# Query and key projections of attention and of the expert mix as two rounded passes

**Trace summary.** How to read it: one execution, slowest core, us unless ns; L and a number is a source line. 1 busy time by engine, 2 the same in 40 slices (tenths; PEclk the granted TensorE clock), 3 DMA queues, 4 the chain that set the end, 5 groups by cost and what they waited for, 6 DMA issues and landing times. The chain is left out here.

```text
span 2140.2 us, 51742 instructions
## 1 busy us (share of the span) xinstructions
PE 1945.5 (91%) x19533; PEld 1358.7 (63%) x19533; DVE 1248.5 (58%) x2198; ACT 1019.2 (48%) x2532; POOL 816.8 (38%) x1525
## 2 busy tenths in 40 slices
PE   3999999999999977999977999999999999999983
PEld 1777777777777766777753555555556666665652
DVE  4566666565666535666642444444356777776885
ACT  1565555565555543344432444444445454544541
POOL 1344343434434320444451433343302333433456
PEclk7999999999999988999975999999999999999995
DMA  2000000000000001000000000000000000000000
GB/s 82 21 11 11 11 10 10 18 12 10 10 11 0 1 1 40 1 1 1 1 1 1 2 1 0 0 0 1 2 2 3 2 5 5 7 6 6 7 5 15
DMA packets 17202, 17.74 MB, mean 8 GB/s; under 512 B 11553, under 2 KB 13633, under 8 KB 17025
## 3 DMA queue, kind: packets, MB, share of 16 engines
q1 hardware_dynamic: 17024, 15.36, 2.4%
HBM read 13.26 MB, written 2.10 MB: 7 GB/s over the span
## 5 line engine op out<-in xcount | busy, mean ns | idle before, releaser
L466 PE MATMUL pc<-cv_h,cv_ws 128*128 128x512 f32 x2112 | 560.5, 411 | 9.9 <-POOL cv_h L342 9.8
L466 PEld LDWEIGHTS pc<-cv_h,cv_ws 128*128 128x128 f32 x2112 | 388.7, 192 | 110.1 <-issue 9.7
L2119 DVE TENSOR_REDUCE mx_mx<-mx_pS 128x8 f32<-128x1024 f32 x128 | 156.9, 1225 | 108.3 <-PE mx_pS L1823 77.9
L325 POOL CAST cv_h<-cv_h 128x508 fp32r<-128x508 f32 x64 | 39.0, 609 | 416.7 <-DVE cv_h L643 416.7
L846 PE MATMUL ml_p<-ml_z1s,ml_w2s 128*128 128x512 f32 x768 | 190.7, 399 | 0.0
L643 DVE SCALAR_TENSOR_TENSOR cv_h<-pa,cv_h 128x512 fp32r<-128x512 f32 x256 | 164.7, 684 | 40.0 <-ACT cv_h L531 40.0
L531 ACT ACTIVATE cv_h<-pa 128x512 fp32r<-128x512 f32 x256 | 138.0, 589 | 49.5 <-PE pa L420 32.5
L846 PEld LDWEIGHTS ml_p<-ml_z1s,ml_w2s 128*128 128x128 f32 x768 | 140.1, 188 | 30.4 <-issue 2.2
L545 ACT ACTIVATE tok<-pt 128x128 f32<-128x128 f32 x448 | 118.0, 281 | 80.0 <-PE pt L432 80.0
L1823 PE MATMUL mx_pS<-mx_kT,mx_qT 32*128 32x128 f32 x2048 | 152.0, 287 | 0.0
L1832 PE MATMUL mx_pS<-mx_qA,mx_kT 32*128 32x128 f32 x2048 | 151.0, 286 | 0.0
(11 more groups left out here) (268 smaller groups left out, 4168.0 us busy)
## 6 DMA issues: line engine op xcount, KB each, us to landing
cv_xw<-x SPq DMA_DIRECT2D x16, 512.0 KB, 3.3
out<-tok SPq DMA_DIRECT2D x16, 128.0 KB, 2.0
weights<-mlp_w SPq DMA_DIRECT2D x1, 1024.0 KB, 7.8
feat<-w SPq DMA_DIRECT2D x1, 512.0 KB, 6.2
feat<-w SPq DMA_DIRECT2D x2, 256.0 KB, 7.2
weights<-masks SPq DMA_DIRECT2D x1, 512.0 KB, 3.4
weights<-ffq SPq DMA_DIRECT2D x1, 320.0 KB, 4.0
weights<-mlp_w SPq DMA_DIRECT2D x1, 256.0 KB, 5.3
```

The source lines that it names most:

```text
L466: m = pe.matmul(pc[:, b, :], ws[:, a, first_tap[kind] + k, :], src[k][:, c], start=(at == 0), stop=(at == total - 1))
L2119: dve.tensor_reduce(mx[:, :, :].rearrange("p e (n c) -> p n e c", c=HP)[:, ns, :, DH], pS[:, ns, :].rearrange("p n (e t) -> p n e t", e=NE ...
```

**Timings so far.**

- time, median of 3 runs: 2137.05 us (2131.13 to 2140.59)
- profiled execution: time, span: 2142.11 us, 2140.2 us
- TensorE (PE) busy: 1945.5 us, 91% of the span
- VectorE (DVE) busy: 1248.5 us, 58%
- ScalarE (ACT) busy: 1019.2 us, 48%
- GpSimd (POOL) busy: 816.8 us, 38%
- mean granted TensorE clock: 0.947 of full speed

**Task.**

```python
# attention, x: (64, 128, 64) after a layer norm; Q, K: (8, 32, 64)
q = einsum('btd,hrd->bhtr', x, Q)
k = einsum('bud,hrd->bhur', x, K)
scores = einsum('bhtr,bhur->bhtu', q, k) / sqrt(d)
ctx = einsum('bhtu,bud->bhtd', softmax(scores), x)
out = einsum('bhtd,hde->bte', ctx, VO)
# mix: 4 heads (n) of 16 channels (d), 4 experts (e)
sx = einsum('bsh,ndh->bnsd', x, hl_w) + hl_b
pad = sx == 0
q = einsum('bnsd,neod->bneso', sx, wq)
k = einsum('bnsd,nod->bnso', sx, wk)
v = einsum('bnsd,nod->bnso', sx, wv)
scores = einsum('bnesd,bntd->bnest', q, k) * d ** 0.5 + causal
qkv = where(pad, 0, einsum('bnest,bntd->bnesd', softmax(scores), v))
# then the gates over the experts, a residual, layer norms, a small MLP and a last gate
```

**Change tried.** Values that feed the query and key projections are split into a rounded part and the rest, which stand on different partitions of one tile: in attention the rounded part on partitions 0 to 63 and the rest on 64 to 127; in the mix within each band of 32 partitions, 16 and 16. The weights are split as well (`wh` rounded, `wl` the rest). Each projection becomes two rounded matmuls into the same bank, one with `wh` and one with `wl`. In attention the transposed tile is made twice as tall, and VectorE subtracts to get the rest; in the mix GpSimd makes the split tile by two operations. The row of ones that went through the projections of the mix is now set by biases and constants. Several places in the pipeline of the mix move.

```diff
 # attention
-        xs = tmp("xs", [P, GB, D])
+        xs = tmp("xs", [P, GB, 2, D])
+        wh, wl = tmp("wh", [P, 4, P], F32R), tmp("wl", [D, 4, P], F32R)
-        xT = tmp("xT", [D, BANK])
+        xB = tmp("xB", [P, BANK], F32R)
-        PIECES = {(0, 1): 0, (1, 0): 1, (2, 0): 2, (2, 1): 3, (3, 0): 4}
+        PIECES = {(0, 1): 0, (1, 1): 1, (2, 0): 2, (2, 1): 3, (3, 0): 4}
+        def twice(g):
+            return group_of(g).unsqueeze(2).broadcast_to((P, GB, 2, D))
-                    pool.tensor_copy(xs[:, :, :], group_of(g + 1)).then_inc(s_xs, 1)
+                    pool.tensor_copy(xs[:, :, :, :], twice(g + 1)).then_inc(s_xs, 1)
-                        m = pe.transpose(pM[0:D, b * P:(b + 1) * P], xs[:, b, :], ident[:, :])
+                        m = pe.transpose(pM[:, b * P:(b + 1) * P], xs[:, b, :, :].rearrange("p a d -> p (a d)"), ident[:, :])
                     pe.wait_ge(s_qev, g * QP + k)
-                    m = pe.matmul(pM[:, :], wqk[:, k - 1, :], xT[:, :], start=True, stop=True)
+                    pe.wait_ge(s_low, g + 1)
+                    pe.matmul(pM[:, :], wh[:, k - 1, :], xB[:, :], start=True, stop=False)
+                    m = pe.matmul(pM[:, :], wl[:, k - 1, :], xB[0:D, :], start=False, stop=True)
+            dve.tensor_copy(wh[:, :, :], wqk[:, :, :]).then_inc(s_wh, 1)
+            dve.wait_ge(s_wh, 1)
+            dve.tensor_tensor(wl[:, :, :], wqk[0:D, :, :], wh[0:D, :, :].bitcast(F32), ALU.subtract).then_inc(s_wl, 1)
+            def low_parts(g):
+                dve.wait_ge(s_qev, g * QP + 1)
+                dve.tensor_tensor(xB[D:P, :], pM[D:P, :], xB[D:P, :].bitcast(F32), ALU.subtract).then_inc(s_low, 1)
+                if has(0) and r % GB == 1 and piece_at(it, r, 1) is not None:
+                    low_parts(it * 2 + r // GB + 1)
 # mix
-    LAG = 22
+    LAG = 23
-        PIECES = {(0, "a"): KX, (0, "b"): KSX, (0, "d"): KQ, (1, "a"): KQ + 1, (1, "d"): KQ + 2, (2, "a"): KQ + 3, (2, "d"): KK, (3, "d"): KV}
-        TOKEN = {(13, "b"): X1, (14, "b"): X2, (15, "a"): X3, (23, "b"): X4}
+        PIECES = {(0, "a"): KX, (0, "b"): KSX, (1, "b"): KQ, (1, "d"): KQ + 1, (2, "a"): KQ + 2, (2, "d"): KQ + 3, (3, "a"): KK, (3, "d"): KV}
+        TOKEN = {(13, "a"): X1, (14, "b"): X2, (15, "b"): X3, (24, "d"): X4}
-                    m = pe.matmul(pM[:, :], wqk[:, NE if k == KK else k - KQ, :], sxT[:, :], start=True, stop=True)
+                    i = NE if k == KK else k - KQ
+                    pe.wait_ge(s_sB, g + 1)
+                    pe.matmul(pM[:, :], wh[:, i, :], sB[:, :], start=True, stop=False)
+                    m = pe.matmul(pM[:, :], wl[:, i, :], sB[:, :], start=False, stop=True)
+        def parts(pool, g):
+            pool.wait_ge(s_qev, g * QP + KSX + 1)
+            pool.tensor_scalar(sh[:, :], sxT[:, :], low, None, ALU.mult).then_inc(s_sh, 1)
+            pool.wait_ge(s_sh, g + 1)
+            pool.tensor_tensor(sB[:, :], sh[:, :].bitcast(F32), sxT[:, :], ALU.add).then_inc(s_sB, 1)
             # GpSimd's body of a step
+                if has(0) and r % GB == 0 and piece_at(it, r, "a") is not None:
+                    parts(pool, g + 1)
                 late = group_at(it, r, has, 8)
                 if late:
                     mixture(*late)
...
             # VectorE's body of a step: links one step later
-                on(10, spread_of)
+                on(10, centred)
+                on(11, spread_of)
...
-                on(9, centred)
...
-                on(11, scaled)
+                on(12, scaled)
```

More of the change, by code:

```diff
@@ L75 @@
 POOLING = (("ident", P, (P,)), ("upto", P, (P,)), ("before", P, (P,)), ("iota", P, (TN + 1,)), ("n4", P, (2,)))
-LATER = (("wqk", TN, (4, P)), ("vo", P, (4, TN)), ("msel", P, (2, P)), ("masks", P, (8, P)), ("hlw", P, (2, P)),
-         ("hlb_col", P, (1,)), ("hlb", P, (TN,)), ("ffv", P, (P,)), ("ffq", P, (5, P)), ("selg", P, (4, 84)),
+LATER = (("wqk", P, (4, P)), ("vo", P, (4, TN)), ("msel", P, (2, P)), ("masks", P, (8, P)), ("hlw", P, (2, P)),
+         ("hlb_col", P, (1,)), ("rowc", P, (4,)), ("hlb", P, (TN,)), ("ffv", P, (P,)), ("ffq", P, (5, P)), ("selg", P, (4, 84)),
          ("gateb", P, (16,)), ("fc1", P, (P,)), ("fc1b", P, (1,)), ("fc2", P, (P,)), ("fc2b", 32, (2 * P,)),
@@ L1166 @@
 SecondNorm = namedtuple("SecondNorm", "summed square squared inverse scaled normalised s_w")
-FirstGroup = namedtuple("FirstGroup", "copies parts piece take constants")
+FirstGroup = namedtuple("FirstGroup", "copies parts piece take constants weights")
 def attn_phase(nc, sem, wts, xn, tok, block, banks, first):
@@ L1207, in attn_phase @@
         s_y, s_w, s_half, s_add = (sem("at_" + n) for n in ("y", "w", "half", "add"))
+        s_wh, s_wl, s_low = sem("at_wh"), sem("at_wl"), sem("at_low")
         s_n, s_nsq, s_nvar, s_nstd = (sem("at_" + n) for n in ("n", "nsq", "nvar", "nstd"))
-        PIECES = {(0, 1): 0, (1, 0): 1, (2, 0): 2, (2, 1): 3, (3, 0): 4}
+        PIECES = {(0, 1): 0, (1, 1): 1, (2, 0): 2, (2, 1): 3, (3, 0): 4}
         OPENING = {(NG * GB - 4, 1): 0, (NG * GB - 3, 0): 1, (NG * GB - 3, 1): 2, (NG * GB - 2, 0): 3, (NG * GB - 2, 1): 4,
@@ L1278, in _ @@
         def _(pool):
-            pool.tensor_copy(xs[:, :, :], group_of(0)).then_inc(s_xs, 1)
+            pool.tensor_copy(xs[:, :, :, :], twice(0)).then_inc(s_xs, 1)
             pool.tensor_copy(xv[0][:, :, :], group_of(0)).then_inc(s_xv, 1)
+            first.weights(pool)
             def body(it, r, has):
@@ L1328, in piece @@
                     for b in range(GB):
-                        m = pe.transpose(pM[0:D, b * P:(b + 1) * P], xs[:, b, :], ident[:, :])
+                        m = pe.transpose(pM[:, b * P:(b + 1) * P], xs[:, b, :, :].rearrange("p a d -> p (a d)"), ident[:, :])
                 else:
                     pe.wait_ge(s_qev, g * QP + k)
-                    m = pe.matmul(pM[:, :], wqk[:, k - 1, :], xT[:, :], start=True, stop=True)
+                    pe.wait_ge(s_low, g + 1)
+                    pe.matmul(pM[:, :], wh[:, k - 1, :], xB[:, :], start=True, stop=False)
+                    m = pe.matmul(pM[:, :], wl[:, k - 1, :], xB[0:D, :], start=False, stop=True)
                 m.then_inc(s_q, 1)
+            pe.wait_ge(s_wl, 1)
             for k in range(QP):
@@ L1410, in take @@
                 act.wait_ge(s_q, g * QP + (k + 1))
-                dst, src = (xT[:, :], pM[0:D, :]) if k == 0 else ((qT if k <= HG else kT)[gp][:, (k - 1) % HG, :], pM[:, :])
+                dst, src = (xB[:, :], pM[:, :]) if k == 0 else ((qT if k <= HG else kT)[gp][:, (k - 1) % HG, :], pM[:, :])
                 act.activation(dst, src, ACT.Copy).then_inc(s_qev, 1)
@@ L1453, in _ @@
             dve.memset(mhalf[:, :], -0.5).then_inc(s_prep, 1)
+            low_parts(0)
             first.constants(dve)
@@ L1487, in mix_phase @@
     WG = D + NH + NH * NE
-    LAG = 22
+    LAG = 23
+    PREP = 10
     SCALE = float(np.sqrt(DH))
-    LINKS, FL = 13, 3
+    LINKS, FL, DL = 10, 3, 3
     TP = 4
@@ L1505, in mix_phase @@
         fc1, fc1b, fc2, fc2b, fgate = (wts[n] for n in ("fc1", "fc1b", "fc2", "fc2b", "fgate"))
+        low, high, minus, top_row = (wts["rowc"][:, i:i + 1] for i in range(4))
+        wh, wl = (tmp(n, [P, NE + 1, P], F32R) for n in ("wh", "wl"))
+        sh, sB = (tmp(n, [P, BANK], F32R) for n in ("sh", "sB"))
         eye = tmp("eye", [P, P], BF16)
@@ L1541, in mix_phase @@
         pT, pO = pY[:, 0, :].rearrange("p (e t) -> p e t", e=NE), pY[:, 1, :]
-        s_prep, s_xs, s_q, s_qev = (sem("mx_" + n) for n in ("prep", "xs", "q", "qev"))
+        s_prep, s_xs, s_q, s_qev, s_wh, s_wl, s_sh, s_sB = (sem("mx_" + n) for n in ("prep", "xs", "q", "qev", "wh", "wl", "sh", "sB"))
         s_res, s_resid, s_msk = (sem("mx_" + n) for n in ("res", "resid", "msk"))
@@ L1546, in mix_phase @@
         s_pemark, s_poolmark = sem("mx_pemark"), sem("mx_poolmark")
-        s_c, s_f, s_e, s_sqs, s_std = (sem("mx_" + n) for n in ("c", "f", "e", "sqs", "std"))
+        s_c, s_f, s_d, s_e, s_sqs, s_std = (sem("mx_" + n) for n in ("c", "f", "d", "e", "sqs", "std"))
         s_prod, s_half, s_fg = (sem("mx_" + n) for n in ("prod", "half", "fg"))
@@ L1628, in piece, with heads_of @@
                 else:
-                    m = pe.matmul(pM[:, :], wqk[:, NE if k == KK else k - KQ, :], sxT[:, :], start=True, stop=True)
+                    i = NE if k == KK else k - KQ
+                    pe.wait_ge(s_sB, g + 1)
+                    pe.matmul(pM[:, :], wh[:, i, :], sB[:, :], start=True, stop=False)
+                    m = pe.matmul(pM[:, :], wl[:, i, :], sB[:, :], start=False, stop=True)
             m.then_inc(s_q, 1)
+        def heads_of(t):
+            return t[:, :, :].rearrange("p b (n c) -> p b n c", c=HP)[:, :, :, 0:DH]
         def take(act, g, k, gp):
@@ L1638, in take @@
                 act.activation(sxT[:, :], pM[:, :], ACT.Identity, bias=hlbc[:, 0:1]).then_inc(s_qev, 1)
-            else:
```

(104 more changed lines are left out.)

**After the run.** Change in run time: -0.73%.

The changed kernel takes 2117.30 us (median of six runs, 2114.97 to 2132.35) against 2136.28 us before (median of six, 2131.13 to 2140.59). The ratio is 0.9927, with a 95% interval of 0.9905 to 0.9949: 11 to 20 us less, faster by 0.73%. The forecast of 2080 us, with 2060 to 2104 us, is missed on the upper side. The profiled execution, 2132.35 us with a span of 2130.6 us, is the longest of the six, so its stages are read rather than its whole.

What follows compares the result with a forecast made beforehand. The prediction took TensorE to set the pace in attention and the mix: 2137 us, less 65 saved, plus 10 for waits and 4 for attention's start, gives 2086, leaned to 2080 us, range 2060 to 2104.

Steps and rivals of the forecast that it cites:

- a lean below it to 2080 us: Whole kernel: forecast set under the summed 2086 us, because a projection's own busy time, 1.13 us, would give more.
- Two rounded passes take 0.50 us.: Attention and mix projections: two passes cost 0.25 us each, as in the MLP, against 0.97 us for one full-precision projection.
- the 0.45 us assumed: Attention and mix: TensorE time freed at each of 144 projections, 65 us in all, nearly all reaching the end in attention.
- The mix gives 36 us, less 10 us that go to waits.: Mix: gain from 80 projections, partly hidden by waits such as for VectorE's maximum or an exponential, 10 us lost.
- Added GpSimd work is mostly off the path.: Mix: two more GpSimd operations of 512 columns a group, about 1.27 us each, would mostly not lengthen the kernel.
- strongest way to slower: Mix: GpSimd's operations and wait, some 5 us, enter VectorE's chain in all 16 groups; 80 us return, about 2160 us.
- The 4 us put down for attention's start: Start of attention: wider transposes and preparation of split weights would add perhaps 4 us.

**Why the prediction was wrong.**

The direction was right and the size was not: 57 us were forecast and 19 us (11 to 20 us) measured. The mechanism forecast, two rounded passes in place of one full-precision matmul that the pace of TensorE turns into time, is there. The main cause of the shortfall is the price of the pair of passes in attention: it takes 0.86 us where 0.50 us were put down, and 16 of the 38 missing microseconds are attention's. Next come the mix's own groups, which gave 10 us less than forecast, and a wait in front of the mix's first projection. Of the 57 us, 6 us were no term of the sum, which came to 2086 us, but a lean below it to 2080 us, because a full-precision projection is busy for 1.13 us; the next matmul starts 0.97 us behind it, beside that busy time, so there was nothing more to save.

**"Two rounded passes take 0.50 us."** This term, read from rounded passes of the MLP that take 0.25 us each, was mis-sized, most of all in attention. There the pair takes 0.86 us. Its two passes use 128 and 64 rows of TensorE and the matmul behind them 32, and with each change of the number of rows the next weight load starts 0.43 us behind the one before; in the mix, with 128 rows in both passes, the two loads start 0.11 us apart. A full-precision projection of attention took 1.00 to 1.05 us. So 0.14 to 0.19 us were saved at a projection, of the 0.45 us assumed; a steady group, with four of them, became 0.8 us shorter, and 16 groups 13 us instead of 29 us. With attention's second pass widened to 128 rows the pair took 0.66 us and the kernel 2102.2 us, 15 us less than the changed one; with the mix's second pass narrowed to 64 rows its pair took 0.87 us and the kernel 2135.8 us, as long as the kernel before. The MLP's passes follow each other over 128 rows throughout, so their 0.25 us was the price of a stream and not of a pair among other shapes. The Trainium skill has the rule, in "TensorEngine Tiling (Array Packing)", section "Key Properties": changing the tiling mode drains TensorE. The traces agree: a pair took 0.85 to 0.87 us where the form changed both between its passes and behind them, 0.66 us where it changed only behind them, and 0.54 to 0.57 us where it stayed 128*128.

**"The mix gives 36 us, less 10 us that go to waits."** This was too much. The pairs come near the forecast: four of a group's five take 0.54 to 0.57 us and one 0.66 us, where a full-precision projection took 0.94 to 0.97 us, so that 30 us are saved over 80. But the nine groups of the mix that ran at the full clock in both kernels are only 1.03 us shorter each, some 16 us over 16 groups where 26 us were forecast. In six of them the pairs save 1.9 us a group, by the starts of TensorE's matmuls; TensorE's idle time gives back 0.5 us of that, and the short matmuls with the causal mask, which stand behind the wait for VectorE's maximum, 0.4 us. That wait grew from 3.4 to 11.7 us over 450 us of the mix.

**"Added GpSimd work is mostly off the path."** In the steady groups it is: the passes do not wait for the split tile there. For the first group it was not: GpSimd's split stood behind sums that wait for VectorE, TensorE idled 6.38 us and then ran 6.3 us at a granted clock of 0.50; the first group took 42.82 us instead of 35.14 us. With the split put ahead of those sums and the projections one slot later it took 33.35 us and the kernel 2110.4 us, 7 us less. The prediction's strongest way to slower, a wait of some 5 us for GpSimd in every one of 16 groups, named the right engine and the wrong place: TensorE waited for it once.

**The end of the pipeline was not in the sum.** The links of the mix were moved one step later, and from the last group's eviction to the end it takes 125.7 us instead of 120.9 us. In three experiments that kept the new mix it is 125.6 to 129.2 us, and 122.5 us in the one that kept the mix as before. No run moved the links back alone, so that these 5 us come from them is argued and not shown. The 4 us put down for attention's start were too many: TensorE's wait there for the last constant grew from 5.8 to 7.1 us.

Put together: 13 us from attention's groups and 14 us from 14 groups of the mix at the full clock, less 8 us at the mix's first group, 5 us at the end and 1 us at attention's start, makes 13 us; 11 to 20 us were measured. The profiled execution after also has one group fewer in which the clock falls, 7.5 us; whether the change brought that is open, and with it the sum is 20 to 21 us. Single executions differ by as much through such groups.

**What to carry to other kernels.**

Price a short matmul by its neighbours: the price of a pass in a long stream of one form did not hold where the next matmul used another number of rows or columns; filling a half-empty contraction with rows that add nothing needed can be cheaper than leaving it half empty (64 passes over 128 rows in place of 64 made the kernel 15 us faster). When an engine gets a new duty at the start of a pipeline, look at what stands ahead of it in that engine's program and what that waits for. A busy time that falls is only a gain where the next wait, here VectorE's maximum, leaves room.

**What the hardware showed that was not expected.**

A weight load of the same length (0.18 to 0.19 us) was hidden or not by the number of rows alone: it started 0.10 us behind the previous load for 128 rows after 128, and 0.43 us behind it for 64 after 128.

VectorE's sum `mx_hid + f` (128x256) took 2.04 us in 14 of 16 groups before, in each of them beside GpSimd's product of 128x1024, and 0.42 to 0.43 us in 13 of 16 groups after, where the product no longer ran beside it; in the two groups after where it still did, the sum took 2.04 us again. The timelines, before and after:

```profile
1705.98 2.07 POOL L1705 TENSOR_TENSOR mx_prod<-mx_raw,mx_wg 128x1024 f32<-128x1024 f32 x1 [1.34 <-DVE mx_wg L2047]
...
1706.30 2.04 DVE L2081 TENSOR_TENSOR mx_hid<-mx_hid,mx_f 128x256 f32<-128x256 f32 x1
```

```profile
1702.31 0.43 DVE L2147 TENSOR_TENSOR mx_hid<-mx_hid,mx_f 128x256 f32<-128x256 f32 x1
```

Over 16 groups that is 30.1 us before and 10.4 us after. The Trainium skill, "GPSIMD Engine Reference", section "Specifications", says that GpSimd shares its SBUF interfaces with VectorE and that VectorE's operations with two SBUF inputs contend; the two traces agree. No run isolated it.
